# A graph layer with gathered rows: 31 ring slots, 11 raw groups, and another ending

## The edit

The ring has 31 slots: 19 in `G`, and 12 in the memory where the node rows `x_sb` lay, which now spans 128 partitions. Eleven groups are fetched raw instead of nine. The index columns of the first four tiles are loaded straight from memory by two small DMAs on ScalarE's queue, so that GpSimd's first fetches wait for them and only the fifth for the transposed indices. The last window no longer reads the output back: the second last group's selection is repeated into the last group's window with shifted columns (`L_merge`, built by VectorE in the middle of the loop), both windows add `x`, and SyncE stores the last two windows.

```diff
-    RING = 20
+    GRING = 19
+    XRING = NT // GT
+    RING = GRING + XRING
-    NRAW = 9
+    NRAW = 11
+    NFIRST = 4
-        x_sb = sb("x_sb", [NP, NT, F], f32)
+        x_sb = sb("x_sb", [P, NT, F], f32)
-        G = sb("G", [P, RING, GT, F], f32)
+        G = sb("G", [P, GRING, GT, F], f32)
+        idx_first = sb("idx_first", [P, NFIRST], i32)
+        def edge_rows(g, t):
+            c = g % RING
+            return G[:, c, t, :] if c < GRING else x_sb[:, (c - GRING) * GT + t, :]
...
-            base = sp.value_load(base_c[0:1, NG - 1:NG], min_val=0, max_val=N - WN)
-            sp.wait_ge(S_["out_stored"], 16 * (NG - 1))
-            sp.dma_start(x_win[:, (NG - 1) % AHEAD, :], out[bass.ds(base, WN), :]).then_inc(xw_in[(NG - 1) % AHEAD], 16)
+            store_window(sp, NG - 2)
+            store_window(sp, NG - 1)
...
-            pool.wait_ge(S_["idx_ready"], 1)
             for g in range(NRAW):
-                if g == 1:
-                    pool.wait_ge(S_["idx_ready"], 2)
                 for t in tiles_in(g):
-                    pool.indirect_dma_start(G[:, g, t, :], None, x[:, :], idx_of(g * GT + t)).then_inc(raw_in[g], 16)
+                    k = g * GT + t - FIRST_T
+                    if k < NFIRST and k % 2 == 0:
+                        pool.wait_ge(S_[f"first_in{k // 2}"], 16)
+                    if k == NFIRST:
+                        pool.wait_ge(S_["idx_ready"], 2)
+                    pool.indirect_dma_start(G[:, g, t, :], None, x[:, :], first_idx(k) if k < NFIRST else idx_of(g * GT + t)
+                                            ).then_inc(raw_in[g], 16)
...
         def _(act):
+                for k in range(0, NFIRST, 2):
+                    act.dma_start(idx_first[:, k:k + 2], src[k * P:(k + 2) * P].rearrange("(t p) -> p t", p=P)).then_inc(S_[f"first_in{k // 2}"], 16)
...
+            def select_again():
+                g = NG - 2
+                pe.wait_ge(S_["L_merge_done"], 1)
+                wait(pe, "fin_done", g)
+                for t in range(GT):
+                    pe.matmul(sel_ps[(g + 1) % 2][0:WN, 0:F + 1], L_merge[:, t, :], ST[:, g % 2, t, :], start=(t == 0), stop=False)
...
                 if s >= 1:
                     select(s - 1)
+                if s == NG - 1:
+                    select_again()
```

More of the change, by code:

```diff
@@ L50, in gnn_kernel @@
     RS = 4
-    NRAW = 9
+    NRAW = 11
     NSTEP = NB + NRAW
-    assert NRAW <= RING
+    assert NRAW <= GRING
+    NFIRST = 4
     q_table = nc.dram_tensor("q_table", (N, F), f32, kind="Internal").ap()
@@ L103, in gnn_kernel @@
         wide = sb("wide", [R, GR], f32)
-        near_end = sb("near_end", [R, 1], i32)
+        last_bases = sb("last_bases", [P, 2], i32)
+        last_bases_f = sb("last_bases_f", [P, 2], f32)
+        last_step = sb("last_step", [P, 1], f32)
         near_end_f = sb("near_end_f", [R, 1], f32)
+        rel_fits = sb("rel_fits", [P, GT], f32)
+        rel_merge = sb("rel_merge", [P, GT], f32)
+        L_merge = sb("L_merge", [P, GT, WN], f32)
         reaches = sb("reaches", [R, GR], f32)
@@ L147, in gnn_kernel @@
             p_done p_hi p_sub p_mid p_lo
-            src_f_dve src_f_act src_T idx_ready base_c_ready dve_row change_ready rows_ready rel_last_ready wide_ready
+            first_in0 first_in1 src_f_dve src_f_act src_T idx_ready base_c_ready dve_row change_ready rows_ready rel_last_ready wide_ready
             rel_T rel_col_ready rows_stored anyw_ready dve_small
-            px_done gi_done h_done m_done scan_done onehot_done tr_done st_evac L_done sel_done fin_done res_done
+            px_done gi_done h_done m_done scan_done onehot_done tr_done st_evac L_done L_merge_done sel_done fin_done res_done
             out_stored released
@@ L196, in source @@
         def source(s, t):
-            return x_sb[:, s * BT + t, :] if s < NB else G[:, s - NB, t, :]
+            return x_sb[0:NP, s * BT + t, :] if s < NB else G[:, s - NB, t, :]
         def dve_tiles(s):
@@ L204, in act_tiles, with store_window @@
             return [t for t in tiles_at(s) if t % 2 == 1]
+        def edge_rows(g, t):
+            c = g % RING
+            return G[:, c, t, :] if c < GRING else x_sb[:, (c - GRING) * GT + t, :]
+        def store_window(eng, g):
+            base = eng.value_load(base_c[0:1, g:g + 1], min_val=0, max_val=N - WN)
+            eng.wait_ge(S_["res_done"], g + 1)
+            wait(eng, "out_stored", 16 * g)
+            eng.dma_start(out[bass.ds(base, WN), :], res[:, g % RS, :]).then_inc(S_["out_stored"], 16)
         block = ctx.enter_context(nc.Block())
@@ L262, in load_windows @@
                 wait(sp, "res_done", g - AHEAD + 1)
-                if g < NG - 1:
-                    sp.dma_start(x_win[:, c, :], x[bass.ds(base, WN), :]).then_inc(xw_in[c], 16)
+                sp.dma_start(x_win[:, c, :], x[bass.ds(base, WN), :]).then_inc(xw_in[c], 16)
             p_planes_stored(sp)
@@ L290, in idx_of, with first_idx @@
                 return bass.IndirectOffsetOnAxis(ap=idx_all[:, j // MT, j % MT:j % MT + 1], axis=0)
-            pool.wait_ge(S_["idx_ready"], 1)
+            def first_idx(k):
+                return bass.IndirectOffsetOnAxis(ap=idx_first[:, k:k + 1], axis=0)
             for g in range(NRAW):
-                if g == 1:
-                    pool.wait_ge(S_["idx_ready"], 2)
                 for t in tiles_in(g):
-                    pool.indirect_dma_start(G[:, g, t, :], None, x[:, :], idx_of(g * GT + t)).then_inc(raw_in[g], 16)
+                    k = g * GT + t - FIRST_T
[5 more added lines that the diff above has]
+                                            ).then_inc(raw_in[g], 16)
             pool.wait_ge(S_["anyw_ready"], 1)
@@ L306, in gather @@
                 for t in tiles_in(g):
-                    pool.indirect_dma_start(G[:, c, t, :], None, q_table[:, :], idx_of(g * GT + t)).then_inc(signal, 16)
+                    pool.indirect_dma_start(edge_rows(g, t), None, q_table[:, :], idx_of(g * GT + t)).then_inc(signal, 16)
             def flat(table):
@@ L368, in slow_gather @@
                 for t in tiles_in(g):
-                    pool.indirect_dma_start(G[:, g % RING, t, :], None, p_table[:, :],
+                    pool.indirect_dma_start(edge_rows(g, t), None, p_table[:, :],
                                             bass.IndirectOffsetOnAxis(ap=idx_p[:, t:t + 1], axis=0),
@@ L414, in _ @@
         def _(act):
+            with nc.allow_non_contiguous_dma(reason="an index per partition"):
+                for k in range(0, NFIRST, 2):
+                    act.dma_start(idx_first[:, k:k + 2], src[k * P:(k + 2) * P].rearrange("(t p) -> p t", p=P)).then_inc(S_[f"first_in{k // 2}"], 16)
             act.dma_start(w1_sb[:, :, :], w1.rearrange("(a k) f -> k a f", a=2)).then_inc(S_["weights_in"], 16)
@@ L431, in small_loads @@
                     act.dma_start(end_row[:, 0:NG - 1], bass.AP(dst.tensor, GE - FRONT - 1, [[GE * NG, 1], [GE, NG - 1]])).then_inc(S_["base_in"], 16)
-                    act.dma_start(near_end[:, :], bass.AP(dst.tensor, (NG - 2) * GE - FRONT, [[0, R], [1, 1]])).then_inc(S_["dst_in"], 16)
+                    act.dma_start(last_bases[:, :], bass.AP(dst.tensor, (NG - 2) * GE - FRONT, [[0, P], [GE, 2]])).then_inc(S_["dst_in"], 16)
             def copy_x():
@@ L526, in evacuate @@
                                ACT.Copy).then_inc(S_["st_evac"], 1)
[L528 to L532, removed]
             act.wait_ge(S_["base_c_ready"], 1)
             act.wait_ge(S_["x_copied"], 16)
-            for s in range(NG + 2):
+            for s in range(NG + 1):
                 if s < NG:
                     hidden(s)
-                if 1 <= s <= NG:
+                if s >= 1:
                     evacuate(s - 1)
-                if s >= 2:
-                    store_window(s - 2)
+                if 2 <= s < NG:
+                    store_window(act, s - 2)
         @block.tensor
@@ L614, in add_q @@
                 for t in tiles_in(g):
-                    i = pe.matmul(A_ps[g % 2][:, t * P:(t + 1) * P], G[:, g % RING, t, :], ident[:, :], start=False, stop=(t == GT - 1))
+                    i = pe.matmul(A_ps[g % 2][:, t * P:(t + 1) * P], edge_rows(g, t), ident[:, :], start=False, stop=(t == GT - 1))
                 i.then_inc(S_["gi_done"], 1)
@@ L635, in select @@
                     i = pe.matmul(sel_ps[g % 2][0:WN, 0:F + 1], L[:, g % 2, t, :], ST[:, g % 2, t, :],
-                                  start=(t == 0), stop=(t == GT - 1))
+                                  start=(t == 0 and g < NG - 1), stop=(t == GT - 1))
                 i.then_inc(S_["sel_done"], 1)
+            def select_again():
[4 more added lines that the diff above has]
+                    pe.matmul(sel_ps[(g + 1) % 2][0:WN, 0:F + 1], L_merge[:, t, :], ST[:, g % 2, t, :], start=(t == 0), stop=False)
             broadcast_p(0)
@@ L726, in _ @@
             dve.tensor_scalar(base_f[:, :], by_group[:, :, 0], float(N - WN), 0.0, ALU.min, ALU.max)
```

(19 more changed lines are left out.)

## The computation

```python
h = jnp.maximum(_layernorm(x, axis=-1), 0.0)
row, col = src, dst                               # sorted by dst
x_col = h[col]
feat = jnp.concatenate([x_col, h[row] - x_col], axis=-1)
messages = jax.nn.relu(feat @ W1 + b1) @ W2 + b2
out = jax.ops.segment_max(messages, col, num_segments=6250)
out = jnp.where(jnp.isneginf(out), 0.0, out)
return x + out
```

## The kernel as it stood

| | |
|---|---|
| time, median of 3 runs | 1015.35 us |
| time of the profiled execution | 1014.29 us |
| its span in the profile | 1012.5 us |
| TensorE matmul busy | 836.8 us (83%) |
| GpSimd busy, 791 instructions | 743.3 us (73%) |
| VectorE busy | 522.7 us (52%) |
| ScalarE busy | 294.3 us (29%) |
| chain that ended last: GpSimd, DMA, TensorE | 35%, 17%, 11% |
| chain that ended last: "issue" | 20% |

### Its profile

The page is one execution under the profiler, slowest core; times in us unless marked ns, Lnnn a source line. Parts: engine busy times, 40 slices in busy tenths (PEclk is TensorE's granted clock), DMA queues, the critical chain, the costliest instruction groups (busy, mean ns, idle before and its releaser), DMA issues.

```text
span 1012.5 us, 18154 instructions
## 1 busy us (share of the span) xinstructions
PE 836.8 (83%) x4872; PEld 559.4 (55%) x4872; DVE 522.7 (52%) x1291; ACT 294.3 (29%) x533; POOL 743.3 (73%) x791
## 2 busy tenths in 40 slices
PE   4673599999999999999878878878888888788785
PEld 3562366666666666666555545555555555455553
DVE  5872356556556556556544444444444544444443
ACT  4872322322322322332222222222222222222221
POOL 5767577777777777777777777777777777777773
PEclk9995699999999999999999999999998999999999
DMA  9539555555555555555544444444544444444431
GB/s 217 168 110 301 151 154 142 135 138 140 138 136 141 136 134 140 140 136 138 128 120 120 123 121 123 122 120 115 130 120 112 124 125 121 120 122 121 120 81 32
DMA packets 109176, 134.52 MB, mean 133 GB/s; under 512 B 50265, under 2 KB 67491, under 8 KB 108885
## 3 DMA queue, kind: packets, MB, share of 16 engines
q1 hardware_dynamic: 71642, 73.96, 27.5%
q0 software_dynamic: 25024, 51.30, 20.6%
q10 hardware_dynamic: 12408, 8.09, 2.7%
HBM read 120.63 MB, written 15.82 MB: 135 GB/s over the span
## 4 chain that ended last, share of the span: by engine, by line
POOL 35%; issue 20%; DMA 17%; PE 11%; DVE 8%; ACT 6%; ACTq 2%; SPq 0%; DVEq 0%; POOLq 0%
POOL G L307 35%; DMA out_dram<-res 9%; PE bank L621 7%; ACT H L519 4%; DMA p_planes<-p_part 3%; DMA G<-q_table,idx_all 3%; PE bank L615 2%; DVE onehot L768 2%; DVE res L796 2%; DVE t_win L792 2%; ACTq L529 1%; PE bank L635 1%; DMA end_row<-in_dst_dram 1%; DMA x_sb<-in_x_dram 1%; ACT ST L525 1%
## 5 line engine op out<-in xcount | busy, mean ns | idle before, releaser
L307 POOL DMA_INDIRECT G<-q_table,idx_all x748 | 709.9, 949 | 238.2 <-issue 223.9
L785 DVE TENSOR_TENSOR_SCAN S<-rowbuf,S,bank 128x512 f32<-128x512 bf16 x195 | 249.6, 1280 | 423.0 <-PE bank L621 421.3
L519 ACT ACTIVATE H<-bank,b_col 128x512 f32<-128x512 f32 x196 | 134.7, 687 | 660.1 <-PE bank L615 355.3
L615 PE MATMUL bank<-ident,G 128*128 128x128 f32 x1564 | 231.3, 292 | 86.6 <-DMA G<-q_table,idx_all 86.3
L615 PEld LDWEIGHTS bank<-ident,G 128*128 128x128 f32 x1564 | 193.8, 195 | 130.2 <-DMA G<-q_table,idx_all 106.4
L635 PEld LDWEIGHTS bank<-ST,L 128*42 128x42 f32 x1568 | 161.4, 118 | 152.7 <-ACT ST L525 144.4
L621 PE MATMUL bank<-H,w_sb 128*128 128x512 f32 x392 | 225.4, 658 | 23.2 <-ACT H L519 0.3
L635 PE MATMUL bank<-ST,L 128*42 128x129 f32 x1568 | 213.0, 278 | 0.7 <-ACT ST L525 0.7
L627 PE MATMUL bank<-ident,S 128*128 128x128 f32 x784 | 121.1, 278 | 0.5 <-DVE S L785 0.4
L525 ACT ACTIVATE ST<-bank 128x512 f32<-128x512 f32 x196 | 115.5, 589 | 4.0 <-PE bank L627 3.8
L621 PEld LDWEIGHTS bank<-H,w_sb 128*128 128x128 f32 x392 | 60.7, 193 | 97.9 <-ACT H L519 97.3
(11 more groups left out here) (73 smaller groups left out, 210.9 us busy)
## 6 DMA issues: line engine op xcount, KB each, us to landing
rowbuf<-rows_dram SPq DMA_DIRECT2D x196, 256.0 KB
G<-q_table,idx_all POOLq DMA_INDIRECT x748
p_win<-p_planes SPq DMA_DIRECT2D x196, 31.5 KB
out_dram<-res ACTq DMA_DIRECT2D x196, 21.0 KB
x_win<-in_x_dram SPq DMA_DIRECT2D x195, 21.0 KB
p_planes<-p_part SPq DMA_DIRECT2D x12, 336.0 KB
out_dram<-in_x_dram ACTq DMA_DIRECT2D x1, 3125.0 KB, 15.4
q_table<-q_rows SPq DMA_DIRECT2D x12, 224.0 KB
```

The costliest lines, as they stand in the source:

```text
L307: pool.indirect_dma_start(G[:, c, t, :], None, q_table[:, :], idx_of(g * GT + t)).then_inc(signal, 16)
L519: act.activation(H[:, g % 2, :], A_ps[g % 2][:, :], ACT.Relu, bias=b1_col[:, :]).then_inc(S_["h_done"], 1)
L615: i = pe.matmul(A_ps[g % 2][:, t * P:(t + 1) * P], G[:, g % RING, t, :], ident[:, :], start=False, stop=(t == GT - 1))
L785: dve.tensor_tensor_scan(S[:, k, :], rowbuf[:, g % AHEAD, 1, :], M_ps[:, :], initial, ALU.add, ALU.max).then_inc(S_["scan_done"], 1)
```

## Forecast, written ahead of the run

GpSimd's train of 782 indirect fetches, one every 1.25 us, was taken to set the end; 3 us at the start, 6.7 us for the slots and 2.2 us at the end sum to 12 us: 1003.3 us, between 999.5 and 1007.

## Timing with the edit

Faster: a run takes 1.5% less time than it did.

The changed kernel takes 999.76 us, the median of 4 runs from 999.5 to 1000.44, beside 1015.24 us for the kernel before in the same runs. The ratio is 0.985, with a 95% interval of 0.9833 to 0.9867. Timed a second time, in a later series, it took 999.04 us beside 1014.58 us, a ratio of 0.9848 (0.9829 to 0.9866).

What follows compares the result with a forecast made beforehand.

Steps and rivals of the forecast that it cites:

- the slot stop: GpSimd's 7.0 us wait for a slot: 31 slots remove it, first slot needed back at about 160 us; 6.7 us gained.
- the main loop's later start: Two more raw groups start the loop some 6 us later, near 122 us; not paid, since it catches up with the fetches.
- 3 us would be gained at the start: First fetch on GpSimd: from 7.13 to 3.5 us by direct column loads, 0.5 us given back at the fifth fetch.
- the 3.73 us of idle time before the first q fetch: On GpSimd, labelled issue: taken for the way into the branch, not a wait for the stores; stays, nothing gained.
- the case in which another 3 us would go: GpSimd's idle time before the first q fetch is the q table after all: another 3 us gained; no separate chance given.
- the new ending would give 2.2 us: Behind the last fetch: last sum about 2.9 us earlier without the readback, less some 0.7 us for the repeated selection.
- a dearer fetch: GpSimd's fetches cost 1.27 us instead of 1.25 us: 16 us more over 782, 1019 us; chance of slower 0.03.
- the second stop: GpSimd's 3.73 us idle ahead of the first q fetch, taken for the way into the branch, which stays: no gain.
- the terms of the slots and of the start: On GpSimd: 6.7 us from the removed wait for a slot and 3 us from the earlier first fetch.

## Looking back

### Why the prediction was right, and which step of it failed

The time fell from 1015.24 to 999.76 us, by 15.5 us, and the main cause is the ring. GpSimd issues 782 indirect fetches, one every 1.25 us, and this train spans nearly the whole kernel, so each stop in it that is not made good moves the end. The Trainium skill, in "DMA: Bandwidth & Descriptors", section "SWDGE vs HWDGE vs iDMA", says that for DMAs issued from GpSimd a core of GpSimd computes the descriptors in software. The trace agrees as far as it goes: GpSimd itself is busy 0.944 us at each fetch. With 20 slots the train of the kernel before stopped 6.7 us for a slot before the 79th fetch. The 31 slots alone took the kernel from 1013.99 to 1007.34 us, 6.65 us; and the changed kernel with 20 slots took 1014.25 us, no better than the kernel before. So 6.65 us are the ring's by itself, and the rest of the gain, that of the earlier start, the two more raw groups and the new ending together, is had only with it.

*That the slot stop would go and cost nothing in its place: right.* The forecast was 6.7 us, and that the first slot would be needed back only near 160 us. The first fetch into a used slot came at 160.10 us and did not wait.

*That the main loop's later start would not be paid: right.* It started at 119.46 us instead of 115.88 us; 122 us was forecast. The loop ran at about 4 us a group (TensorE began to add q rows at 400.04, 404.04 and 408.04 us) while fetches come at 5 us a group. The chain of work that ended last in the changed kernel shows that it caught up (start, length, what):

```profile
530.70 2.64 DMA out_dram<-res
589.19 4.68 DMA x_sb<-q_table,idx_all
719.55 4.34 DMA G<-q_table,idx_all
985.33 3.17 DMA G<-q_table,idx_all
```

Until 535 us the longest pieces of the chain are the output stores, one behind the other; from 545 us on the chain goes mostly through GpSimd's fetches, down to the last one. In the kernel before, this change lies between 463 and 478 us. That the later start moved it is not shown, since in a second profile of the same changed kernel it lies between 438 and 445 us. What shows that the later start is not paid is the tail behind the last fetch: it is 13.2 us with eleven raw groups as with nine, where the loop started at 115.80 us.

*That 3 us would be gained at the start: right in size.* The first fetch came 3.96 us earlier and 0.75 us went at the third and fifth fetch, 3.2 us net. But this gain needs the raw groups. With nine raw groups and all else of the change, the first q fetch started at 53.33 us as before the change, so everything gained ahead of it was lost there.

*That the 3.73 us of idle time before the first q fetch were the way into the branch and would stay: wrong.* This is the step that failed. They were the wait for the stores of the q table. With eleven raw groups the wait is gone (0.30 us idle, 3.4 us gained), and with nine it grew to 7.24 us and ended at the same 53.33 us. The label "issue" on that row was taken at its word; the view of the q table's own instructions from 40 to 60 us in the kernel before names GpSimd's line 307 as the one who waited for its stores (us, times):

```profile
who waited for it (us, times):
  POOL G L307: 3.7, 1
```

The prediction had named this as the case in which another 3 us would go.

*That the new ending would give 2.2 us, 2.9 us without the readback less 0.7 us for the repeated selection: too much by half a microsecond or more.* Between the traces before and after, the tail fell by 2.65 us. But with the old ending put back into the changed kernel it grew only by 1.7 to 1.8 us, and the time by 1.2 us in the same series. The repeated selection delayed the last selection by 0.4 to 0.5 us (0.7 us was forecast). The readback is the term that was too large: between the last selection's start and the last sum it cost 3.07 us in the kernel before (4.56 us with it, 1.49 us without), but only 2.2 us where it was put back into the changed kernel (3.72 us). The old ending's tail was 15.8 us in the kernel before and 14.9 to 15.0 us in the changed one. This 0.9 us is that same difference, and most of it is in the store that the readback waits for: it was issued 0.25 us after the last selection's start instead of 0.55 us, and landed after 1.4 us instead of 1.75 us. Why is open.

*That a dearer fetch, 1.27 us instead of 1.25 us, was the strongest way to the other side: it did not come.* The first profile after showed 1.2513 us instead of 1.2492 us per fetch, 1.6 us over the train, but the same kernel showed 1.2497 us in the second.

The sum by the two traces: 3.96 - 0.75 + 3.4 + 6.7 = 13.3 us at GpSimd's stops, less some 2 us for the slower rhythm of that execution and a few longer fetches, is the 11.35 us by which the last fetch starts earlier; with 2.65 us at the tail it is the 14.0 us between the spans. The medians differ by 15.5 us, and 12 us were forecast; the 3.4 us of the second stop are as large as that difference. The other deviations cancel, and that is luck: 0.2 us more at the start, 0.45 us more at the tail between these two traces, 2 us less for the rhythm and the longer fetches, and 1.5 us by which the medians differ more than the spans of the two profiled executions. So 999.76 us lies only 0.26 us above the lower end of the range from 999.5 to 1007 us, because the second stop was put at nothing; the terms of the slots and of the start were right by their mechanism.

### What to carry to other kernels

When one engine's train of issues fills the span, list its stops in order of time and ask of each what ends it: a gain ahead of a stop that ends at a fixed time only makes that stop longer, so an earlier start, more work to fill the gap and more slots may be worth little apart and much together. Here the slots needed can be estimated from the rates: they must last from the first fetch, at 3 us, until the consumer has read its first group, at about 121 us, and at one group per 5 us these are some 24 slots. No kernel between 20 and 31 slots was run. An "issue" label on an instruction with several waits ahead of it is to be checked in the view of the tile that it needs.

### What the runs showed that was not expected

The parts of the change are far from additive: the ring alone gave 6.65 us, and all the others together gave nothing without it (ratio 1.0001), but about 8 us with it (1007.34 us for the ring alone, 999.04 to 999.76 us for the whole change).

The times of the kernels with 20 slots spread more than the others: 1011.93 to 1016.55 us (9 executions) for the kernel before in one series and 1013.17 to 1016.0 us (10) for the changed kernel with 20 slots, beside 998.67 to 999.65 us (5) for the changed kernel, 1006.8 to 1007.72 us (4) for the ring alone and 1004.28 to 1006.18 us (4) for the changed kernel with nine raw groups. A slot stop ends with the main loop's start, which hangs on the stores of the p planes, and so would carry their spread to the end; this is argued from the order of the work, no run isolates it, and the numbers of executions differ.

One loss in the train of fetches stayed. In every trace six to nine fetches between 60 and 112 us took over 1 us, up to 1.87 us, together 2.2 to 3.3 us above their usual 0.945 us. GpSimd does not wait there; the fetches themselves are longer, and no run says why.
